# Four graph layers on one core: a fifth raw slot, an earlier start, and row sums counted in other sweeps

## The chip, the cores and the metric

The kernel runs on one core of a Trainium2 chip. The metric is the device time in microseconds (us); three runs of the kernel before gave 1611.01, 1612.65 and 1615.08 us, a median of 1612.65 us.

Engine names as the profile has them: PE is TensorE's matmul part and PEld its weight load, DVE is VectorE, ACT is ScalarE, POOL is GpSimd, SP is SyncE (here it only issues transfers).

## The reference

`x` is a 4096 x 128 matrix of node features and `adj` a 4096 x 4096 matrix `A` of edge weights, both fp32. Four layers follow one another, each with a residual and a layer norm:

```python
u, v = x, ...
for _ in range(3):
    v = mlp_uv(A @ u)          # three dense 128x128 layers, each with bias and leaky relu
    u = mlp_vu(A @ v)          # (the last u is not needed)
x = layernorm(x + v)
A_hat = A + I;  d = rowsum(A_hat);  A_norm = A_hat / sqrt(d_i) / sqrt(d_j)
x = layernorm(x + (A_norm @ x) @ W1.T + b1)
x = layernorm(x + relu(A_norm @ (x @ W2) + b2))
x = layernorm(x + (A.T @ x) / colsum(A))
```

So there are eight products with the big matrix, one after the other: five for the MLP layer, then one each. The normalisations need the row sums and the column sums of `A`.

## The kernel before

**Sweeps.** Each of the eight products is a *sweep*. `A` is cut into 8 x 8 blocks of 512 x 512 floats (1 MB each); block (i, j) multiplies block j of the sweep's operand into block i of its result, which collects in one of four PSUM banks `acc`. All of `A` doesn't fit into the core's memory, so blocks are streamed: 368 loads of 1 MB. There are fewer than 8 x 64 = 512, because in most sweeps a block that has been loaded is used twice, for the sweep that runs and, into the banks `part`, for the one after (a *double*); a *single* is used once. Sweep 0 takes result block 0 with its 8 blocks, then row 1, and so on; rows are in pairs (0,1), (2,3), (4,5), (6,7), and in row i the blocks of the own pair and of later ones are singles, those of the earlier pairs doubles. Odd sweeps go through the rows the other way round. Where a sweep begins there is an *opening*, some ten singles, whose order is written out by hand in the table `OPENING`; they fill the time in which the last results of the sweep before go through their dense layers. Sweeps 6 and 7 (the last convolution and the last layer) share nothing: all their blocks are singles. This order (the list `USES`) is the same in both kernels.

**One block's path.** SP issues the load of block n into one of four *raw slots* (`raw`, L405), as soon as block n-4 has been read by everyone. A block is worked in two halves, called *granules*. For each granule ACT rounds the values to fp32r, which writes `mat_hi` (L453), and DVE subtracts to get the rest, `mat_lo` (L559); both go to one of five *split slots*, which is free once PE has used the granule five places earlier. PE then makes three matmuls for each of the granule's two strips (L811, L812, L813), high by high, low by high, high by low. In some places of sweeps 5 and 6 a block is used *natively*, in fp32 straight from the raw slot (L807), which holds the raw slot until PE is done.

**Counting.** Row and column sums of `A` come from the same blocks during sweeps 0 to 3. For each granule that `is_counted` picks, POOL adds its two strips to `row_sums` (L425, two instructions), and ACT does its rounding in two pieces with an accumulating output (L457) in place of one (L453). The raw slot is free only when POOL has added too (L403). Each granule is counted once: 128 granules, 32 in each of the four sweeps. Of the blocks inside a pair (load.i // 2 == load.j // 2), one half is counted in each of two sweeps.

**Tails.** When a result block is complete, its *tail* follows: it is moved from PSUM to `out_t` (by DVE with the other sweep's part added, L579, or by ACT, L479), goes through dense matmuls (L708, L718) with leaky relus on ACT (L497) into `act_t`, and becomes the operand of the next sweep, again as a high and a low part (`u_hi`, `u_lo`, L506 and L647). From sweep 4 on there is a layer norm in it, all small operations on DVE. In sweep 4 these use two more buffers, `pre_t` and `act_n`.

**What sets the order.** Every engine runs its own list in order. The lists come from one loop over t, the number of the granule use; the tables `TENSOR_PLACES`, `SCALAR_PLACES` and `VECTOR_PLACES` say how many uses after a tail's last matmul each of its steps stands. A granule's rounding stands at the t at which its split slot becomes free. So a step that waits holds up everything behind it on its engine.

**Start and end.** ACT issues the load of the first dense weight `w`, SP that of block 0 of x transposed and then the first block of `A`. PE multiplies each block of x by that weight (L746, which the code calls `first_operand`) before sweep 0 can use it. ACT issues the loads of the constants between its first granules (L467 to L471). Just before load 72, at the opening of sweep 1, SP loads x again for the residual, in two transfers of 1 MB (L394). At the end POOL stores each result block (L439).

## Time and profile before

| | |
|---|---|
| median of three runs | 1612.65 us |
| the profiled execution's own time | 1611.6 us |
| its span, from the first to the last instruction | 1609.5 us |
| PE busy | 1556.8 us, 97% |
| DVE busy | 1208.9 us, 75% |
| ACT, POOL busy | 929.8 us, 58%; 512.7 us, 32% |
| moved by DMA | 394 MB, 245 GB/s on average |
| mean granted clock of TensorE | 0.995 of full speed |

The table is from the page. A busy share says how long an engine worked, not whether anybody waited for it. The waits of PE are in another view, which names for each idle stretch what ended it. A matmul of 512 columns is listed as 0.39 us long but the next begins 0.23 us after it: they are pipelined, and it is the distance of the starts that counts. At the lower of TensorE's two clocks (1.2 instead of 2.4 GHz) this distance is 0.43 us.

### The profile page before, as it was taken

How to read it: one execution, taken by the hardware profiler on the slowest of the kernel's cores; microseconds unless marked ns; L12 is line 12 of the kernel's file. 1: busy time of each engine (PE TensorE's matmuls, PEld its weight loads, DVE VectorE, ACT ScalarE, POOL GpSimd, SP SyncE). 2: the span in 40 equal slices, each digit the busy share in tenths (PEclk: the TensorE clock that was granted, in tenths of full speed). 3: DMA queues.
4: the chain of work that ended last, by engine and by line, in shares of the span. 5: the costliest groups of instructions: out<-in, count | busy, mean ns of one | idle time of the engine just before them, and what ended most of it. 6: DMA issues, size and time to landing. Idle time of an engine off the chain costs nothing.

```text
span 1609.5 us, 19289 instructions
## 1 busy us (share of the span) xinstructions
PE 1556.8 (97%) x6856; PEld 1241.6 (77%) x6856; DVE 1208.9 (75%) x1545; ACT 929.8 (58%) x1423; POOL 512.7 (32%) x286
## 2 busy tenths in 40 slices
PE   7999999999999999999999999999999999999997
PEld 6788887678876788878888778876888766777775
DVE  6988775875658755687665787669875679999998
ACT  5775655755557555575553564555545535667774
POOL 2155755575554937449372000001000011000000
PEclk9999999999999999999999999999999999999999
DMA  9977655864557545575555565556666588899995
GB/s 344 352 287 262 215 207 201 309 222 158 207 189 279 212 165 205 205 288 195 182 200 183 186 239 201 210 183 237 236 219 219 185 320 332 325 329 366 369 363 210
DMA packets 56172, 394.19 MB, mean 245 GB/s; under 512 B 6416, under 2 KB 7056, under 8 KB 8720
## 3 DMA queue, kind: packets, MB, share of 16 engines
q1 hardware_dynamic: 54432, 390.09, 66.9%
q0 software_dynamic: 640, 2.10, 0.3%
q8 instruction: 56, 0.92, 0.2%
q10 hardware_dynamic: 1008, 0.79, 0.1%
q14 instruction: 36, 0.29, 0.1%
HBM read 390.86 MB, written 2.10 MB: 244 GB/s over the span
## 4 chain that ended last, share of the span: by engine, by line
PE 76%; DVE 15%; DMA 5%; ACT 2%; issue 2%; ACTq 0%; POOL 0%; DVEq 0%; SPq 0%
PE acc L811 15%; PE acc L813 14%; PE acc L812 14%; DVE mat_lo L559 11%; PE part L811 8%; PE part L813 8%; PE part L812 8%; DMA raw<-stream 4%; PE tail L708 3%; PE tail L718 2%; ACT mat_hi L453 2%; PE acc L807 1%; DVE sum_n L605 1%; PE tail L728 1%; DVE stats L616 1%
## 5 line engine op out<-in xcount | busy, mean ns | idle before, releaser
L559 DVE TENSOR_TENSOR mat_lo<-raw,mat_hi 128x1024 fp32r<-128x1024 f32 x716 | 998.0, 1427 | 348.9 <-ACT mat_hi L453 245.8
L453 ACT ACTIVATE mat_hi<-raw 128x1024 fp32r<-128x1024 f32 x588 | 609.0, 1056 | 340.1 <-PE part L813 204.8
L811 PE MATMUL acc<-mat_hi,u_hi 128*128 128x512 f32 x1432 | 585.7, 409 | 22.1 <-DVE mat_lo L559 19.7
L425 POOL TENSOR_TENSOR row_sums<-row_sums,raw 128x512 f32<-128x512 f32 x256 | 480.0, 1875 | 373.0 <-DMA raw<-stream 351.6
L813 PE MATMUL acc<-mat_hi,u_lo 128*128 128x512 f32 x1432 | 559.4, 391 | 0.0
L812 PE MATMUL acc<-mat_lo,u_hi 128*128 128x512 f32 x1432 | 558.7, 390 | 0.0
L811 PEld LDWEIGHTS acc<-mat_hi,u_hi 128*128 128x128 f32 x1432 | 269.6, 188 | 104.5 <-issue 49.0
L812 PEld LDWEIGHTS acc<-mat_lo,u_hi 128*128 128x128 f32 x1432 | 269.9, 188 | 63.2 <-issue 11.5
L813 PEld LDWEIGHTS acc<-mat_hi,u_lo 128*128 128x128 f32 x1432 | 269.3, 188 | 57.4
L811 PE MATMUL part<-mat_hi,u_hi 128*128 128x512 f32 x576 | 236.7, 411 | 0.0
L812 PE MATMUL part<-mat_lo,u_hi 128*128 128x512 f32 x576 | 225.5, 391 | 0.0
L813 PE MATMUL part<-mat_hi,u_lo 128*128 128x512 f32 x576 | 225.5, 391 | 0.0
L457 ACT ACTIVATE mat_hi<-raw 128x512 fp32r<-128x512 f32 x256 | 159.0, 623 | 87.7 <-PE part L813 77.5
L419 POOL TENSOR_TENSOR raw<-raw,ident 128x512 f32<-128x512 f32 x16 | 24.5, 1531 | 478.7 <-DMA raw<-stream 478.7
L812 PEld LDWEIGHTS part<-mat_lo,u_hi 128*128 128x128 f32 x576 | 108.8, 189 | 26.3 <-issue 5.3
L811 PEld LDWEIGHTS part<-mat_hi,u_hi 128*128 128x128 f32 x576 | 108.7, 189 | 26.2 <-issue 5.3
L813 PEld LDWEIGHTS part<-mat_hi,u_lo 128*128 128x128 f32 x576 | 108.8, 189 | 23.1
L439 POOL DMA_DIRECT2D out_blocks<-sum_n x8 | 4.5, 559 | 241.6 <-DVE sum_n L639 241.6
L708 PE MATMUL tail<-act_t,w 128*128 128x512 f32 x144 | 74.8, 600 | 2.6 <-ACT act_t L497 2.6
L497 ACT ACTIVATE act_t<-out_t,b_mlp 128x512 f32<-128x512 f32 x24 | 17.4, 724 | 73.8 <-DVE out_t L579 73.8
L497 ACT ACTIVATE act_t<-tail,b_mlp 128x512 f32<-128x512 f32 x72 | 48.6, 675 | 17.3 <-PE tail L708 17.3
L457 ACT ACTIVATION_READ_ACCUMULATOR mat_hi<-raw 128x1 f32 x256 | 48.0, 187 | 0.0
(71 smaller groups left out, 586.5 us busy)
## 6 DMA issues: line engine op xcount, KB each, us to landing
raw<-stream SPq DMA_DIRECT2D x368, 1024.0 KB, 5.0
x_res<-stream SPq DMA_DIRECT2D x8, 256.0 KB, 9.4
x_res<-stream SPq DMA_DIRECT2D x2, 1024.0 KB, 8.1
out_blocks<-sum_n POOLq DMA_DIRECT2D x8, 256.0 KB, 6.6
w<-weights ACTq DMA_DIRECT2D x1, 448.0 KB, 7.0
b_rows<-row_biases ACTq DMA_DIRECT2D x3, 64.0 KB, 7.1
w<-weights ACTq DMA_DIRECT2D x1, 64.0 KB, 5.3
ident<-constants ACTq DMA_DIRECT2D x1, 64.0 KB, 6.7
```

What stands on the lines that cost most here:

```text
L419: nc.gpsimd.tensor_tensor(diagonal_squares(load), diagonal_squares(load), over_tiles(ident[:]), ALU.add).then_inc(diagonal_added, 1)
L425: nc.gpsimd.tensor_tensor(row_sums[:, here], row_sums[:, here], raw_of(g)[:, t * BLOCK:(t + 1) * BLOCK], ALU.add).then_inc(row_added, 1)
L453: nc.scalar.activation(mat_hi[:, split_slot(g), :], raw_of(g), ACT.Copy).then_inc(hi_done, 1)
L457: done = nc.scalar.activation(mat_hi[:, split_slot(g), t * BLOCK:(t + 1) * BLOCK], raw_of(g)[:, t * BLOCK:(t + 1) * BLOCK], ACT.Copy, accu ...
L497: nc.scalar.activation(act_t[n % 2][:], source[:], ACT.Prelu, bias=b_mlp[:, bias:bias + 1], alpha=LEAK).then_inc(act_ready[k], 1)
L559: nc.vector.tensor_tensor(mat_lo[:, split_slot(g), :], raw_of(g), mat_hi[:, split_slot(g), :].bitcast(f32), ALU.subtract).then_inc(lo_done, 1)
L605: done = nc.vector.scalar_tensor_tensor(sum_n[n % 2][:, tile(c)], natural[:, tile(c)], scale[:, jt:jt + 1], b_rows[:, 2, :] if kind == CON ...
L708: nc.tensor.matmul(where[:], w[:, (tail.sweep % 2) * 3 + k, :], act_t[n % 2][:], start=True, stop=True).then_inc(dense_done[k - 1], 1)
L718: done = nc.tensor.matmul(where[:, tile(c)], act_t[n % 2][:, tile(c)], w[:, layer, :], start=True, stop=True)
L811: nc.tensor.matmul(target[:], high[:, tile(jt)], hi, start=start, stop=False)
L812: nc.tensor.matmul(target[:], high[:, tile(jt)], lo, start=False, stop=False)
L813: done = nc.tensor.matmul(target[:], low[:, tile(jt)], hi, start=False, stop=stop)
```

## The change

The edits, in the order in which a block meets them:

1. `RAW_SLOTS` is 5. The room comes from `act_t`, `pre_t` and `act_n`, which are gone: the leaky relus write `out_t` in place, and the steps of sweep 4 use `sum_n`. In turn `out_t` is held until the tail's last dense matmul has read it (the wait on `natural_done`).
2. SP issues the first weight's load itself, ahead of x. The first block comes in two transfers of half a megabyte, and x's block 1 between them.
3. DVE clears `out_t[0]`, and PE makes three matmuls of 512 columns on it before anything else; their result is not used.
4. `is_counted`: blocks inside a pair are counted whole, rows 4 to 7 in sweep 0 and rows 0 to 3 in sweep 1. Before, they were counted by halves in sweeps 0 and 2 or 1 and 3. Counted granules by sweep are now 40, 40, 24, 24.
5. x for the residual comes by blocks of 256 KB, each ahead of every second load from load 192 on (in sweep 4), not in one piece before load 72.
6. The last result block is stored by SP, the other seven by POOL.
7. `w` is split once into a high and a low part at t = 14, one more instruction on ACT and one on DVE, of 768 columns each. Nothing reads the parts, since `SPLIT_DENSE` is False; so also `SCALAR_NORMALISES` is empty.

```diff
-RAW_SLOTS = 4
+RAW_SLOTS = 5
-X_RES_LOAD = 72
+X_RES_AFTER = 8
+WARM_UP = 3
+SPLIT_DENSE = False
+SCALAR_NORMALISES = ()
+X_RES_LOADS = [FIRST_LOAD + 2 * k for FIRST_LOAD in [[x.phase for x in LOADS].index(KINDS.index(MLP_LAST)) + X_RES_AFTER]
+               for k in range(BLOCKS)]
 def is_counted(g):
     ...
     if load.i // 2 == load.j // 2:
-        return load.phase == 2 * (load.j % 2) + half
+        return load.phase == (0 if load.i >= BLOCKS // 2 else 1)
-        act_t = [sb(f"act_t{k}", [P, BLOCK]) for k in range(2)]
-        pre_t = sb("pre_t", [P, BLOCK])
-        act_n = sb("act_n", [P, BLOCK])
+            sp.dma_start(w[:, 0, :], weights[:, 0, :]).then_inc(weight_loaded, 16)
             for n, load in enumerate(LOADS):
-                if n < BLOCKS:
+                if n < BLOCKS and n != 1:
+                    load_x_transposed(n)
+                if n in X_RES_LOADS:
+                    k = X_RES_LOADS.index(n)
+                    if k == 0:
+                        sp.wait_ge(x_natural, BLOCKS)
+                        sp.wait_ge(dense_done[1], FIRST_NORMED)
+                    sp.dma_start(x_res[:, cols(k)], stream[k // TILES, :, cols(k % TILES)]).then_inc(x_loaded[k], 16)
...
+                if n == 0:
+                    sp.dma_start(raw[:, 0, 0:GRANULE], stream[where, :, 0:GRANULE]).then_inc(first_half_loaded, 16)
+                    load_x_transposed(1)
...
+            sp.wait_ge(normed, len(TAILS) - FIRST_NORMED)
+            sp.dma_start(out[TAILS[-1].i, :, :], sum_n[TAILS[-1].n % 2][:]).then_inc(last_stored, 16)
...
-            act.dma_start(w[:, 0, :], weights[:, 0, :]).then_inc(weight_loaded, 16)
+                if t == WEIGHTS_SPLIT:
+                    act.wait_ge(constants_loaded, CONSTANTS)
+                    act.wait_ge(x_natural, BLOCKS)
+                    nc.scalar.activation(w_hi[:], w[:, 0:6, :], ACT.Copy).then_inc(w_hi_ready, 1)
...
+            nc.vector.memset(out_t[0][:], 0.0).then_inc(warm_set, 1)
...
                     if tail.has_part:
-                        if n >= 2 and TAILS[n - 2].kind in (MLP_U, MLP_LAST):
-                            dve.wait_ge(act_ready[0], n - 1)
-                        elif n >= 2:
+                        if n >= 2:
                             dve.wait_ge(natural_done, n - 1)
...
+            pe.wait_ge(warm_set, 1)
+            for _ in range(WARM_UP):
+                nc.tensor.matmul(part[0][:], out_t[0][:, tile(0)], out_t[0][:], start=True, stop=True)
             first_operand(0)
```

SP's list at the start of the program, before:

```order
L389 DMA x_res<-stream 128x512
L405 DMA raw<-stream 128x2048
L389 DMA x_res<-stream 128x512
L405 DMA raw<-stream 128x2048
L389 DMA x_res<-stream 128x512
L405 DMA raw<-stream 128x2048
```

and now:

```order
L445 DMA w<-weights 128x128
L443 DMA x_res<-stream 128x512
L465 DMA raw<-stream 128x1024
L443 DMA x_res<-stream 128x512
L468 DMA raw<-stream 128x1024
L468 DMA raw<-stream 128x2048
L443 DMA x_res<-stream 128x512
L468 DMA raw<-stream 128x2048
```

The weight stands first, the first block is in two pieces with x's second block between them, and with five slots SP also gets to one more block before it has to wait for a slot.

ACT's list at the opening of sweep 1, loads 70 to 76; a `mat_hi` row with `col_sums` is a counted granule, two pieces each, one without is a granule that isn't. Before:

```order
L453 ACTIVATE mat_hi<-raw 128x1024 x2
L497 ACTIVATE act_t<-out_t,b_mlp 128x512
L453 ACTIVATE mat_hi<-raw 128x1024
L457 ACTIVATE mat_hi,col_sums<-raw 128x512 x2
L453 ACTIVATE mat_hi<-raw 128x1024
L457 ACTIVATE mat_hi,col_sums<-raw 128x512 x2
L497 ACTIVATE act_t<-tail,b_mlp 128x512
L497 ACTIVATE act_t<-out_t,b_mlp 128x512
L453 ACTIVATE mat_hi<-raw 128x1024 x3
L497 ACTIVATE act_t<-tail,b_mlp 128x512
L453 ACTIVATE mat_hi<-raw 128x1024 x2
L497 ACTIVATE act_t<-tail,b_mlp 128x512
```

and the same place now, from load 71 on:

```order
L565 ACTIVATE out_t<-out_t,b_mlp 128x512
L524 ACTIVATE mat_hi,col_sums<-raw 128x512 x4
L520 ACTIVATE mat_hi<-raw 128x1024 x2
L565 ACTIVATE out_t<-tail,b_mlp 128x512
L565 ACTIVATE out_t<-out_t,b_mlp 128x512
L524 ACTIVATE mat_hi,col_sums<-raw 128x512 x6
L565 ACTIVATE out_t<-tail,b_mlp 128x512
L524 ACTIVATE mat_hi,col_sums<-raw 128x512 x4
L565 ACTIVATE out_t<-tail,b_mlp 128x512
```

The tail's steps stand where they stood; the granules of loads 71, 73, 74 and 75 are now all counted, by POOL too, and those of load 72 no more.

## Rows read from the trace of the kernel before

**Rows 1.** PE's waits, whole span: who for whom, us in total, times, longest.

```profile
PE acc L811 <- DVE mat_lo L559: 19.7, 32, 1.5
...
PE tail L746 <- DMA w<-weights: 6.0, 1, 6.0
```

**Rows 2.** The chain over the first 20 us: start, us, what.

```profile
0.74 5.26 DMA w<-weights
...
6.04 2.09 PE tail L746 x8
...
10.00 2.08 DVE mat_lo L559
...
12.22 0.76 PE acc L811
```

**Rows 3.** PE's timeline, 13 to 42 us: start, us, instruction, idle before.

```profile
13.64 0.63 PE L811 MATMUL acc<-mat_hi,u_hi 128*128 128x512 f32 x1
14.06 0.63 PE L812 MATMUL acc<-mat_lo,u_hi 128*128 128x512 f32 x1
...
16.49 1.06 PE L746 MATMUL tail<-w,x_res 128*128 128x128 f32 x8
...
41.80 0.47 PE L811 MATMUL acc<-mat_hi,u_hi 128*128 128x512 f32 x1 [0.60 <-DVE mat_lo L559]
```

**Rows 4.** Line L559 alone, over 130 to 147 and 99 to 107 us.

```profile
L559 DVE TENSOR_TENSOR mat_lo<-raw,mat_hi x9: 1226/2308/2321, 129.2 to 146.0; 128x1024 fp32r<-128x1024 f32 x9
...
L559 DVE TENSOR_TENSOR mat_lo<-raw,mat_hi x6: 1220/1225/1226, 99.4 to 106.6; 128x1024 fp32r<-128x1024 f32 x6
```

**Rows 5.** POOL's timeline, 95 to 155 us.

```profile
129.85 21.84 POOL L425 TENSOR_TENSOR row_sums<-row_sums,raw 128x512 f32<-128x512 f32 x10 [7.22 <-DMA raw<-stream]
```

**Rows 6.** Sweep 0, rows 4 to 7: busy PE, PEld, DVE, ACT, POOL.

```profile
118.00:265.00 147.00, 147.00 (x651) 119.48 (x650) 111.68 (x69) 83.41 (x150) 97.30 (x51) 1.00 0.65 230
```

**Rows 7.** DVE's and PE's timelines, 115 to 131 us (sweep 0, row 4).

```profile
115.28 10.70 DVE L559 TENSOR_TENSOR mat_lo<-raw,mat_hi 128x1024 fp32r<-128x1024 f32 x6
...
130.64 0.80 PE L811 MATMUL acc<-mat_hi,u_hi 128*128 128x512 f32 x1
```

**Rows 8.** DVE's and POOL's timelines at the opening of sweep 1.

```profile
302.58 6.12 DVE L559 TENSOR_TENSOR mat_lo<-raw,mat_hi 128x1024 fp32r<-128x1024 f32 x4 [1.73 <-ACT mat_hi L453]
...
311.04 14.61 DVE L559 TENSOR_TENSOR mat_lo<-raw,mat_hi 128x1024 fp32r<-128x1024 f32 x7 [1.74 <-ACT mat_hi L453]
...
301.83 3.52 POOL L425 TENSOR_TENSOR row_sums<-row_sums,raw 128x512 f32<-128x512 f32 x2 [3.80 <-DMA raw<-stream]
```

**Rows 9.** PE's waits at the openings of sweeps 2 and 3 (495:530, 695:722).

```profile
PE acc L811 <- DVE mat_lo L559: 2.6, 3, 1.4
...
PE acc L811 <- DVE mat_lo L559: 1.4, 2, 1.1
```

**Rows 10.** PE's waits over sweep 6 and the start of 7 (1290:1435).

```profile
PE acc L811 <- DVE mat_lo L559: 5.5, 11, 0.9
PE acc L811 <- DVE u_lo L647: 2.2, 1, 2.2
PE tail L728 <- DVE out_t L579: 1.3, 2, 1.0
```

**Rows 11.** DVE's timeline, 1300 to 1330 us.

```profile
1305.78 1.23 DVE L559 TENSOR_TENSOR mat_lo<-raw,mat_hi 128x1024 fp32r<-128x1024 f32 x1 [3.53 <-ACT mat_hi L453]
...
1328.74 1.23 DVE L559 TENSOR_TENSOR mat_lo<-raw,mat_hi 128x1024 fp32r<-128x1024 f32 x1 [2.77 <-ACT mat_hi L453]
```

**Rows 12.** PE's timeline, two tails of sweep 7.

```profile
1482.60 0.66 PE L726 MATMUL tail<-ident,out_t 128*128 128x128 f32 x4 [0.71 <-ACT out_t L479]
...
1553.40 0.65 PE L726 MATMUL tail<-ident,out_t 128*128 128x128 f32 x4 [1.31 <-ACT out_t L479]
```

**Rows 13.** The window 1431:1436: the last numbers are granted clock, DMA share, GB/s.

```profile
1431.00:1436.00 5.00, 3.98 (x11) 3.19 (x12) 4.37 (x5) 3.69 (x4) 0.00 (x0) 0.66 0.96 311
```

**Rows 14.** The timeline's last instruction, on POOL.

```profile
1606.05 0.54 POOL L439 DMA_DIRECT2D out_blocks<-sum_n  x1 [6.19 <-DVE sum_n L639]
```

More of the change, by code:

```diff
@@ L64, with visits @@
 NATIVE = set()
-def visits(sweep):
+def visits(sweep, served):
     outs = order_of(sweep)
@@ L137 @@
 TAIL = {(x.sweep, x.i): x for x in TAILS}
-_opened = sorted((span[0], s, i) for (s, i, own), span in SPAN.items() if own)
-assert [(s, i) for _, s, i in _opened] == [(x.sweep, x.i) for x in TAILS]
+assert all(TAILS[x.n - ACC_BANKS].done < SPAN[x.sweep, x.i, True][0] for x in TAILS[ACC_BANKS:])
 Part = namedtuple("Part", "n sweep i done")
@@ L202, with splits_dense, dense_splits @@
 COLUMN_DEGREES = TAILS[FIRST_NORMED + BLOCKS + 2].done + 8
+WEIGHTS_SPLIT = HALVES * BLOCKS - 2
 END = len(USES) + 40
+def splits_dense(tail):
+    return SPLIT_DENSE and tail.kind == MLP_U and tail.n % BLOCKS != BLOCKS - 1
+def dense_splits(tail):
+    return sum(splits_dense(x) for x in TAILS[:tail.n + 1])
 def place(places, tail, step):
@@ L790, in _ @@
                     load = use.granule // HALVES
-                    pe.wait_ge(raw_loaded[load % RAW_SLOTS], 16 * (load // RAW_SLOTS + 1))
+                    wait_loaded(pe, use.granule)
                     if load in DIAGONALS:
```

157 lines of the change are left out of this document (111 added, 46 removed).

## The prediction

> **What bounds the kernel now.** I read the busy table first: PE works 97% of the span, so what a change of its cover can give is in PE's waits. Their view [rows 1] is second. The longest sum is 19.7 us for `mat_lo`, in 32 waits of at most 1.5 us, and the longest single wait is 6.0 us for the first weight. All waits of PE together are some 44 us. The third view is the chain over the start [rows 2]: the weight lands at 6.00, the product with x takes 2.09 us, and the first real matmul stands at 12.22. The fourth is PE's timeline [rows 3]: until 15 us the matmuls start 0.42 us apart, later 0.23, so TensorE is at the lower of its two clocks there. The last is the timelines of DVE and POOL side by side, because of one thing that they show.
>
> That thing is the price of counting. Line L559, always the same subtraction of 128x1024, takes 1.23 us while POOL is idle and 2.31 us while POOL adds to `row_sums` [rows 4]; back to back its starts are then 2.25 us apart. POOL's adds run at 21.84/10 = 2.18 us each there [rows 5]. PE takes a granule every 1.36 us in singles (6 x 0.227) and every 2.72 in doubles. So DVE keeps up with doubles in either case, but with singles only while POOL is idle. Counting is hidden where doubles are, and not where singles are.
>
> **The start.** Before: product from 6.04 to 8.13, ACT's first operand and high part, DVE's low part from 10.00 to 12.08, matmul at 12.22 [rows 2]. Now the weight is first in SP's queue and half a block is enough for the first granule. The three warm-up matmuls are of the size of the first two dense layers; at the lower clock I put them at about 1.8 us each, so PE is free at about 6.5, and I take 6.2 for the start of the product, about where it was. What changes is behind it. At the full clock the product takes 1.06 us [rows 3] in place of 2.09. The first granule isn't counted any more, so ACT needs about 0.2 us less and DVE 1.23 [rows 4] in place of 2.08. That is 1.0 + 0.2 + 0.85 = 2.1, less 0.2 for the later start: 1.9 us. Then seven matmuls that started 0.42 apart start 0.23 apart: 1.4 us. The wait of 0.60 at 41.80 [rows 3] came because block 8 was counted just then and DVE's subtraction took 2.25 us; it goes with its restart, 0.7. The sum is 4.0 us. If the clock falls back between the product and the first granule, and the warm-up delays the product by 1 us, 1.0 is left; if weight and x land early too, it is 5.0. The fifth slot has its part in it: PE can only stay ahead if blocks 4 to 9 also come earlier, and SP now issues block 4 without a wait.
>
> **Counting in sweep 0.** From 118 to 265 us POOL is busy 97.3 of 147 us, with 24 granules [rows 6]. Now there are 36 in the same blocks (each of the eight blocks of pairs (4,5) and (6,7) is whole, four had a half and four nothing): 97.3 x 36/24 = 146 us. POOL never rests. DVE's 111.7 us grow by 48.7 x (2.31 - 1.23)/2.31 = 23 to 134, which still fits into 147; what doesn't fit is the four singles at the head of rows 4 and 5. In row 4 DVE had ended the third granule's subtraction at 125.98 and PE took it at 130.64 [rows 7], a lead of 4.7 us. Two granules before it, done while POOL rested (7.22 us of rest [rows 5]), now cost 1.05 more each, leaving 2.6. Then five more single granules cost DVE 11.2 us in the 8.1 in which PE gets to the last of them, and one more costs 0.9 beyond PE's step. 3.1 + 0.9 - 2.6 = 1.4 us, and the same in row 5, where the lead is like it. Rows 6 and 7 have two singles each and need 2.7 us of the lead of 4.7: nothing. I take 2.8 us lost, between 0 and 10 (2.5 a row, in all four, if no lead is left).
>
> **Counting at the opening of sweep 1.** This is the worst place. Before, load 71 and 75 were counted by a half; now 71, 73, 74 and 75 are whole, and 76 as before, so POOL has 10 granules x 4.3 = 43 us of work from 291 on, without the rests that it had (3.80 us before 301.83 [rows 8] and 6.3 behind). DVE's four granules from 302.58 took 6.12 us, and would take 9.0 to 9.1; its seven from 311.04 took 14.61, slow already [rows 8]. Before the first four, two granules lose 2.1 us by load 71's whole count, but three others gain as much, since loads 65 and 69 are not counted. ACT's counted roundings are 0.25 us longer each and two of them stand in the chain; two DVE idle stretches of 1.7 us are behind steps of a tail and stay. So the last of these granules is ready 3.0 + 0.5 + about 1.9 us later (the single granule and the load that before found POOL at rest around 309 to 312) = 5.4. PE waits for each of them already, so all of it is PE's. 5.4 us lost, between 2.0 and 7.5.
>
> The Trainium skill speaks against this part even more. Its page "SBUF — State Buffer", section "Who interferes with whom", says that a VectorE instruction with two inputs in SBUF and a GpSimd instruction that reads SBUF exclude each other for the whole instruction. By that, an alternation would cost the sum of both, about 1.23 + 3.52/2 = 3.0 us a granule [rows 8], and the fourteen granules of this opening about 10 us more. The trace has 2.31 [rows 4], less than that sum, so the measured price stands.
>
> **What counting gives back.** In the openings of sweeps 2 and 3 nothing is counted now (five and four blocks had a half). PE waited there 2.6 and 1.4 us for `mat_lo` [rows 9], once or twice behind subtractions of 2.25 us; part of the 2.6 stands behind a dense step and a restart of 0.08 comes with each wait. With all subtractions at 1.23 DVE is 3 to 6 us further there: I take 2.4 and 1.4 = 3.8 us gained, between 2.5 and 4.5.
>
> **The fifth slot.** Where doubles run, every load lands long before its use. It matters in sweeps 6 and 7: PE waited there 5.5 + 2.2 + 1.3 = 9.0 us [rows 10], none of it directly for a DMA. But DVE has hardly a rest from 1290 on, and its two long ones, 3.53 and 2.77 us, end with roundings that had waited for a block [rows 11]. They stand behind blocks that are used natively and hold their raw slot until PE is done. With one more slot the load that follows is issued 4 to 7 us earlier, so both rests go. What DVE does earlier, PE gets earlier, as long as DVE stays behind, and no more than the five split slots let through. 6.3 us of rest, of which I take 4.0 (0 to 9.0). The window behind the 2.2 us wait shows a clock of 0.66 [rows 13]: 1.7 us more if that wait gets short. In sweep 7 ACT, in its rounding after a late block, comes late to empty the bank at a tail: 1.31 in place of 0.71 us [rows 12]; five tails have 0.00 to 0.60 above the shortest, 1.4 in sum. Gained 1.4 (0 to 1.5).
>
> **Edits at nothing.** The last store: POOL issued at 1606.05 and the span ended 3.5 us later [rows 14]. By SP's hardware queue a megabyte takes 5.0 us at the median, 256 KB less; POOL's own closing step drops out. I take 0, from -1.0 (gain) to +2. The split of `w` costs ACT about 0.8 and DVE about 1.0 us at about 43 us, behind the blocks of row 1, where DVE had 1.6 us of lead and has just gained 1.0; uncovered it is 1.8. The residual by blocks: the first is issued two loads ahead of its use, and the 2 MB at the opening of sweep 1 only made a load late that nobody waited for. SP's wait for the dense steps of sweep 3 stands seven uses behind them. `out_t` is held longer, but PE's last dense step of a tail stands seven or more uses ahead of the end of the next but one: no wait.
>
> **The sum.** 4.0 - 2.8 - 5.4 + 3.8 + 4.0 + 1.4 = 5.0 us gained. The profiled execution took 1611.6, 1.05 below the median of the three runs, and would take 1606.6. Against the median it is 1607.6. A measurement of this kernel can tell about 0.3%, 4.8 us, from no change: the bounds are 1607.8 and 1617.5.
>
> **Rivals.**
> (A) The slot gives everything: DVE gets so far ahead that the 9.0 us of sweep 6 go, the clock doesn't fall there (1.7), and the start gives 5.0. That is 5.0 + 5.0 + 1.7 + 1.0 = 12.7, less 0.7 for restarts counted twice: 1600.6. For it: both rests of DVE end at a late block. Against: from 1355 on DVE has no rest at all, and no slot shortens its work.
> (B) The slot gives nothing, because DVE is the bound in sweeps 6 and 7 and what it gains before is used up by the limit of five split slots. 5.0 - 5.4 = -0.4: 1613.0, no change.
> (C) Slower: POOL, never at rest in sweep 0, costs PE 2.5 us in each of rows 4 to 7 (10.0), the same at the two pairs of singles in sweep 1 (5.0), and 5.4 at its opening: 20.4 against gains of 13.2, 1612.65 + 7.2 = 1619.9. It decides from 18 us of loss on. For it: 146 of 147 us. Against: DVE's 134 us fit, and a lead of 4.7 us stands before each row.
> (D) The warm-up matmuls don't raise the clock in time, and delay the product: the start gives 1.0, 1610.6. It is inside the range.
>
> **Chances.** My forecast with its neighbourhood (1603 to 1612, D in it) has 0.45, 0.27 of it below 1607.8; A 0.25; B 0.19; C 0.11. So faster 0.52, same 0.37, slower 0.11. The range goes from 1600 to 1615.
>
> **What would show it.** The first L811 at about 10.3 and at the full clock; POOL busy from about 115 to 265 without a rest; waits for `mat_lo` at the heads of rows 4 and 5; about 5 us more between the first and the last single of sweep 1's opening; no wait for `mat_lo` at the openings of sweeps 2 and 3; DVE's rests of 3.53 and 2.77 us gone and the waits of 1290 to 1435 at 5 us. I am wrong if the subtraction takes 1.23 us while POOL adds, if PE waits longer in sweep 6, or if the losses in sweeps 0 and 1 pass 12 us.

## The result and the profile after

| | median | executions | ratio to the kernel before, 95% |
|---|---|---|---|
| before | 1613.68 us | 1611.01 to 1615.08 | |
| after | 1594.66 us | 1593.57 to 1596.00 | 0.9882 (0.9867 to 0.9897) |

The changed kernel is 19 us faster, where 5 were forecast, and its time lies below the forecast range of 1600 to 1615 us. The profiled execution of the kernel after took 1593.57 us with a span of 1591.6, so 17.9 us of span are to be found between the two traces. PE's waits over the whole span come first, in answer to [rows 1]: engine, who waited for whom, us in total, times, longest.

```profile
PE acc L921 <- DVE mat_lo L641: 15.6, 24, 1.4
PE tail L832 <- ACT out_t L547: 4.8, 7, 0.7
...
PE part L878 <- DVE out_t L630: 1.5, 1, 1.5
```

L921 and L641 are the former L811 and L559. The waits for `mat_lo` fell from 32 to 24. PE's start, in answer to [rows 2, 3]:

```profile
1.46 4.46 PE L878 MATMUL part<-out_t 128*128 128x512 f32 x6 [1.46 <-DVE out_t L630]
5.76 1.05 PE L852 MATMUL tail<-w,x_res 128*128 128x128 f32 x8
...
9.79 0.47 PE L921 MATMUL acc<-mat_hi,u_hi 128*128 128x512 f32 x1 [1.41 <-DVE mat_lo L641]
10.10 0.39 PE L922 MATMUL acc<-mat_lo,u_hi 128*128 128x512 f32 x1
10.33 0.40 PE L923 MATMUL acc<-mat_hi,u_lo 128*128 128x512 f32 x1
```

The product with x takes 1.05 us in place of 2.09, and the first matmuls already start 0.23 us apart. Sweep 0 from 118 to 265 us, in answer to [rows 6] (busy PE, PEld, DVE, ACT, POOL, then granted clock, DMA share, GB/s):

```profile
118.00:265.00 147.00, 145.76 (x643) 117.66 (x642) 133.44 (x67) 85.77 (x183) 139.46 (x69) 1.00 0.61 223
```

POOL went from 97.3 to 139.5 us (146 were forecast) and DVE from 111.7 to 133.4 (134 were forecast). The opening of sweep 1 on DVE, in answer to [rows 8]:

```profile
283.20 15.41 DVE L641 TENSOR_TENSOR mat_lo<-raw,mat_hi 128x1024 fp32r<-128x1024 f32 x9
...
301.23 7.91 DVE L641 TENSOR_TENSOR mat_lo<-raw,mat_hi 128x1024 fp32r<-128x1024 f32 x4 [2.02 <-ACT mat_hi L524]
...
311.75 14.61 DVE L641 TENSOR_TENSOR mat_lo<-raw,mat_hi 128x1024 fp32r<-128x1024 f32 x7 [2.02 <-ACT mat_hi L524]
```

and on POOL, where the two rests of before are gone:

```profile
289.53 61.92 POOL L492 TENSOR_TENSOR row_sums<-row_sums,raw 128x512 f32<-128x512 f32 x29 [20.86 <-DMA raw<-stream]
```

At the openings of sweeps 2 and 3 the view of waits is empty; [rows 9] had five waits there. Sweep 6 and the start of sweep 7 (1275 to 1420 us), in answer to [rows 10]:

```profile
PE acc L921 <- DVE mat_lo L641: 2.7, 6, 0.7
PE acc L921 <- DVE u_lo L741: 2.2, 1, 2.2
```

Both kernels have the same 1024 uses in the same order, so the best comparison is the start of each use in two traces. The table is worked out from the timelines of PE: how much later (+) or earlier (-) than in the first trace of the kernel before a use starts, in us. The second column is that kernel's start.

```
use           before  after  again   4slots oldcnt both   cold   nocnt  spread hold   last
64            116.58  -3.87  -3.60   -3.66  -1.72  -1.22  -3.02  -2.21  -3.48  -3.70  -3.54
128           210.75  -1.95  -1.68   -3.06  -1.67  -1.30  -1.10  -2.29  -1.60  -1.81  -3.18
188 (opening) 299.26  -2.64  -2.37   -3.64  -1.72  -1.31  -1.79  -2.99  -2.30  -2.50  -3.87
194           312.41   0.71   0.99   -2.90  -0.51  -1.61   1.57  -5.78   1.06  -2.58  -4.15
256           412.80   1.00   1.26   -2.20  -2.32  -2.81   1.85  -9.01   1.34  -2.29  -4.94
316 (opening) 500.68   0.93   1.20   -2.26  -2.38  -2.88   1.78  -9.08   1.27  -2.36  -4.45
384           612.55  -3.43  -2.99   -6.62  -2.71  -4.32  -2.58 -13.44  -3.09  -6.72  -8.76
444 (opening) 700.41  -3.48  -3.04   -6.68  -2.76  -4.37  -2.63 -13.49  -3.14  -6.77  -8.81
512           810.64  -6.20  -5.76   -9.39  -1.09  -3.33  -5.34 -16.21  -5.85  -9.49 -10.85
561           893.82  -7.84  -5.74   -7.77   0.56  -6.58  -5.37 -17.84 -11.73 -11.12 -16.72
832 (sweep 6) 1301.69 -9.19  -6.85   -6.94  -0.64  -5.49  -6.64 -19.05 -11.87 -12.35 -16.76
896 (sweep 7) 1407.50-14.39 -11.43   -4.46  -5.52  -4.00 -11.52 -24.11 -16.31 -17.85 -21.14
1023          1597.89-16.59 -15.14   -6.23  -9.29  -5.76 -15.29 -26.31 -18.56 -19.99 -24.91
```

In the head of the table "before" is the start in the first kernel itself, "after" the changed kernel and "again" the changed kernel once more; the others are the experiments below (four slots, the old counting, both, no warm-up, no counting, spread column sums, POOL held back, and the last one). What a stage won or lost is the difference of two rows of a column. In each experiment "the changed kernel" is the kernel after, with a median of 1594.66 us, and the letters of the theories are those of the expectation just above the result.

### The profile page after: what moved, and what is told of

Its sections match the earlier page's. It is cut to its first block and busy times, and to the rows that moved or that the text cites. A ratio compares the mean times of both kernels' runs of the same rounds, so it can differ in the third digit from the quotient of the medians.

```text
span 1591.6 us, 19318 instructions
## 1 busy us (share of the span) xinstructions
PE 1552.4 (98%) x6862; PEld 1240.9 (78%) x6862; DVE 1223.7 (77%) x1547; ACT 935.5 (59%) x1424; POOL 526.1 (33%) x285
## 5 line engine op out<-in xcount | busy, mean ns | idle before, releaser
L641 DVE TENSOR_TENSOR mat_lo<-raw,mat_hi 128x1024 fp32r<-128x1024 f32 x716 | 1013.1, 1446 | 320.9 <-ACT mat_hi L520 219.6
L492 POOL TENSOR_TENSOR row_sums<-row_sums,raw 128x512 f32<-128x512 f32 x256 | 494.9, 1933 | 347.9 <-DMA raw<-stream 322.1
L921 PE MATMUL acc<-mat_hi,u_hi 128*128 128x512 f32 x1432 | 584.9, 408 | 18.4 <-DVE mat_lo L641 15.6
L921 PEld LDWEIGHTS acc<-mat_hi,u_hi 128*128 128x128 f32 x1432 | 269.4, 188 | 97.6 <-issue 41.9
L921 PE MATMUL part<-mat_hi,u_hi 128*128 128x512 f32 x576 | 236.1, 410 | 0.1
L921 PEld LDWEIGHTS part<-mat_hi,u_hi 128*128 128x128 f32 x576 | 108.4, 188 | 26.6 <-issue 5.3
L807 PE MATMUL tail<-out_t,w 128*128 128x512 f32 x144 | 73.6, 592 | 2.9 <-ACT out_t L565 2.9
L565 ACT ACTIVATE out_t<-out_t,b_mlp 128x512 f32<-128x512 f32 x24 | 17.4, 724 | 71.7 <-DVE out_t L659 71.7
L565 ACT ACTIVATE out_t<-tail,b_mlp 128x512 f32<-128x512 f32 x72 | 48.6, 676 | 16.8 <-PE tail L807 16.5
## 6 DMA issues: line engine op xcount, KB each, us to landing
b_rows<-row_biases ACTq DMA_DIRECT2D x3, 64.0 KB, 12.7
```

The source lines that it names most:

```text
L492: nc.gpsimd.tensor_tensor(row_sums[:, here], row_sums[:, here], raw_of(g)[:, t * BLOCK:(t + 1) * BLOCK], ALU.add).then_inc(row_added, 1)
L565: nc.scalar.activation(out_t[n % 2][:], source[:], ACT.Prelu, bias=b_mlp[:, bias:bias + 1], alpha=LEAK).then_inc(act_ready[k], 1)
L641: nc.vector.tensor_tensor(mat_lo[:, split_slot(g), :], raw_of(g), mat_hi[:, split_slot(g), :].bitcast(f32), ALU.subtract).then_inc(lo_done, 1)
L807: nc.tensor.matmul(where[:], w[:, layer, :], out_t[n % 2][:], start=True, stop=True).then_inc(dense_done[k - 1], 1)
L921: nc.tensor.matmul(target[:], high[:, tile(jt)], hi, start=start, stop=False)
```

## Experiments

### The start

```
-WARM_UP = 3
+WARM_UP = 0
```

> The changed kernel without the three warm-up matmuls. Theory H (they are what raises the clock early): the clock rises at about 15 us in place of 4.75, the product with x takes 2.09 us in place of 1.05, and the matmuls until the rise start 0.42 apart: first real matmul at about 10.6 in place of 9.79, and 2.0 to 2.6 us lost in all, 1597.0 us. Rival Q (weight and first half arrive earlier and that is all): less than 0.5 us lost.

1595.14 us (1594.37 to 1597.43), ratio 0.9893 (0.9876 to 0.9910). This lies between the two theories: the medians differ by 0.5 us, and by use 64 this kernel is 0.85 us behind the first trace of the changed one. The eleven traces at the usual clock that keep the warm-up and the new counting of the first rows have won 3.3 to 4.0 us there, 3.65 on average, and this one 3.0, so the warm-up is worth 0.3 to 1.0 us. PE's first rows of that kernel:

```profile
4.97 2.05 PE L852 MATMUL tail<-w,x_res 128*128 128x128 f32 x8 [4.97 <-DMA x_res<-stream]
...
10.01 0.76 PE L921 MATMUL acc<-mat_hi,u_hi 128*128 128x512 f32 x1
10.57 0.63 PE L922 MATMUL acc<-mat_lo,u_hi 128*128 128x512 f32 x1
```

With the warm-up the clock is up early: without it the product takes 2.05 us, not 1.05, and matmuls start 0.43 apart. But the product could begin at 4.97, and with the warm-up it begins at 5.76, behind it. Of the 3.9 us that the start won, 3.0 are left without the warm-up: they are the earlier weight, the half block and the new counting, and the kernel with the old counting below tells the last of these from the others.

### Slot and counting, one at a time

```
-RAW_SLOTS = 5
+RAW_SLOTS = 4
```

> The changed kernel with four raw slots again, everything else as changed. Theory S (the slot works where blocks are used natively): sweeps 6 and 7 take back the 5.7 and 2.2 us that they gave, and the first rounding behind block 71 at the opening of sweep 1 comes late again, 2.5 us more, so that this opening loses the 5.4 us forecast in place of 3.0; the openings of sweeps 2 and 3 keep their 7.2 us. 1594.7 + 10.4 = 1605 us. Rival C (the gains of sweeps 6 and 7 are the earlier arrival of DVE and not the slot): within 2 us of 1594.7. Rival O (the openings of sweeps 2 and 3 were gained by the slot too): 1612 us, all but the start and the last store given back.

1603.90 us (1598.62 to 1608.19), ratio 0.9944 (0.9923 to 0.9964): 9.2 us worse than the changed kernel. S holds for sweep 6, where this kernel loses 2.5 us against the kernel before and the changed one wins 5.2. In sweep 7 (uses 896 to 1023) it wins 1.8 and the changed one 2.2, but the kernel before and the changed one each have a fall of the clock there that this one lacks, and such a fall costs 1.7 us (below): without it some 0.1 would be won. So S fits there too, but by a single trace; the five with four slots scatter over 3 us in sweep 7. In sweeps 4 and 5 (uses 570 to 832, behind the falls near 880 us) the changed kernel wins 1.1 us and this one 0.1.

The openings of sweeps 2 and 3 win 4.36 and 2.71 us with four slots exactly as with five: O has fallen. But the opening of sweep 1 went the other way than S said: from use 188 to 194 it loses 0.74 us with four slots and 3.35 with five. In sweep 0 (uses 64 to 128) it is the same: 0.60 lost with four slots and 1.92 with five. By use 256 the fifth slot has cost 3.4 us where singles are counted. C (the gains of sweeps 6 and 7 are not the slot's) has fallen as well.

```
-        return load.phase == (0 if load.i >= BLOCKS // 2 else 1)
+        return load.phase == 2 * (load.j % 2) + half
```

> The changed kernel with the pairs counted by halves in sweeps 0 to 3 as before, five slots kept. Theory S: sweep 0 wins back its 1.9 us, the opening of sweep 1 its 3.0, and the openings of sweeps 2 and 3 lose most of their 7.2 us: 2.3 us more, 1597.0 us. If the slot alone also shortens the openings of sweeps 2 and 3 (rival O), the old counting is better than the new: 1590 to 1593 us, and this version beats both kernels.

1599.25 us (1597.94 to 1600.69), ratio 0.9915 (0.9895 to 0.9935): the new counting is worth 4.6 us, not 2.3. With the old one sweep 0 wins back its 1.9 us and the opening of sweep 1 (uses 188 to 256) 4.2, but the opening of sweep 2 (uses 316 to 384) wins 0.33 us in place of 4.36 and that of sweep 3 (444 to 512) loses 1.67 in place of winning 2.72. O has fallen here too. S left out the start: by use 64 this kernel has won 1.7 us, the changed one 3.9. So about half of what the start won is the counting (the first granule and block 8 are counted no more), by one trace. These 2.1 us are what the forecast of 2.3 lacks to 4.6; its other two misses, 1.2 us each, cancel.

> Four slots and the old counting together: what is left of the change is the start, the residual by blocks and the last store. If slot and counting add up, the loss of this kernel against the changed one is the sum of the losses of the two kernels before it: 10.4 + 2.3 = 12.7, 1607.4 us; and start (3.9) and last store (1.3) with the clock (1.6) explain what is left to the kernel before, 6.8 us. If the slot was needed for the start as well (blocks 4 to 9), less than 5 us is left to the kernel before.

1606.82 us (1601.50 to 1610.35), ratio 0.9958 (0.9941 to 0.9974). Slot and counting together are worth 12.2 us; alone, 9.2 and 4.6 make 13.8, so they add up within 2 us. The 6.8 us that are left to the kernel before are the forecast's number, but not by its terms: the start has 1.2 of them in the trace, not 3.9, and 3.3 stand at the falls of the clock (uses 512 to 561).

The next kernel makes no additions by POOL at all and leaves the row degrees out. SP's wait for them ahead of a load is gone too, so the edit takes away both what POOL does to DVE and what it does to the loads:

```
-                if is_counted(g):
+                if False:
                     here = cols(LOADS[load].i)
```

> The changed kernel without POOL's additions to row_sums; this leaves the row degrees out of the output, and the two-part roundings of ACT on counted granules stay. Theory P (what counting costs is DVE's subtraction at 2.3 in place of 1.2 us, wherever singles run): sweep 0 wins 1.9 us behind use 64, the opening of sweep 1 wins the 3.6 us that it has over its own length without waits and the 3 us of waits that the kernel before had there as well, and nothing else moves: 1594.7 - 7 = 1587.5 us. Rival D (the openings are bound by the arrival of the loads, whose issue waited for the counts): the subtractions take 1.23 us but the waits stay, and less than 3 us are won: 1592 us or more.

1583.23 us (1582.84 to 1583.69), ratio 0.9816 (0.9801 to 0.9831). P's mechanism fits, and more is won than it said: 11.4 us. Most of it stands at one place: from use 188 to 256 this kernel wins 6.02 us against the kernel before, where the changed one loses 3.64. Counting costs 9.7 us in that opening, and 2.0 in sweep 0 (uses 64 to 128: -2.21 to -2.29 against -3.87 to -1.95). At the start this trace is 1.7 us behind for another reason: PE waited 2.1 us for a block of x. In the opening PE has no wait, against D, and DVE's four subtractions take

```profile
297.39 4.72 DVE L639 TENSOR_TENSOR mat_lo<-raw,mat_hi 128x1024 fp32r<-128x1024 f32 x4 [2.02 <-ACT mat_hi L522]
```

4.72 us in place of 7.91. Of all its 716 subtractions 710 are under 1.26 us long and 3 between 2.25 and 2.35; with counting some 525 and 100 are.

### Why five slots lose more at the opening of sweep 1

```
                 if is_counted(g):
+                    if g == HALVES * 71:
+                        pool.wait_ge(lo_done, SPLIT_RANK[g - 1] + 1)
```

> The changed kernel, in which POOL waits with the count of load 71, the first counted one of sweep 1's opening, until DVE has subtracted the block before it; loads and slots stay as changed. Theory K (the fifth slot lands load 71 earlier, so POOL begins it earlier and slows the subtractions of loads 69 and 70, on which PE waits next; with four slots this opening lost 0.7 us against the kernel before between uses 188 and 194, with five 3.35): held back, the opening wins 2 us, 1592.7 us. Rival M (what POOL doesn't do there it does later, and the subtractions behind are slowed for as much longer): the uses behind 194 lose what those ahead of it win, 1594.7 us.

1590.20 us (1590.03 to 1590.88), ratio 0.9861 (0.9845 to 0.9876): 4.5 us less than the changed kernel by the medians, and 3.4 us in that opening (uses 188 to 256) by the traces. K holds: where the changed kernel loses 3.35 us from use 188 to 194, this one loses nothing (-2.50 to -2.58). The one line's instructions in the changed kernel, just ahead of use 189 (count, shortest/median/longest in ns, first and last start):

```profile
L641 DVE TENSOR_TENSOR mat_lo<-raw,mat_hi x3: 2304/2312/2316, 291.8 to 296.3; 128x1024 fp32r<-128x1024 f32 x3
```

and with POOL held, where the last three of the five are the same granules:

```profile
L643 DVE TENSOR_TENSOR mat_lo<-raw,mat_hi x5: 1224/1226/1226, 288.6 to 294.0; 128x1024 fp32r<-128x1024 f32 x5
```

The whole group of nine subtractions, 15.41 us long in the changed kernel, is

```profile
283.35 11.91 DVE L643 TENSOR_TENSOR mat_lo<-raw,mat_hi 128x1024 fp32r<-128x1024 f32 x9
```

and POOL runs like this (up to the end of the window at 325 us):

```profile
295.39 31.06 POOL L494 TENSOR_TENSOR row_sums<-row_sums,raw 128x512 f32<-128x512 f32 x15 [26.58 <-DVE mat_lo L643]
```

It starts 5.9 us later, and from use 194 to 256 either kernel loses the same 0.3 us (M is wrong): the subtractions behind use 194 were slow in either case, since POOL works through them all.

### What a wait costs

```
+                if t in SHAKES:                       # 16 uses of sweep 4, PE
+                    pe.wait_ge(shaken, SHAKES.index(t) + 1)
+                if t in SHAKES:                       # POOL
+                    pool.wait_ge(use_done, t + 1)
+                    nc.gpsimd.memset(shake_t[:], 0.0).then_inc(shaken, 1)
```

> The changed kernel with 16 added waits of PE in sweep 4, where it has none: after every fourth use PE waits until POOL has seen the use end and has set one column of an unused buffer. Theory W (a wait costs more than the view of waits lists, since the ends of matmuls are modelled late and the first matmul after a wait starts slower): the span grows by the listed idle of the 16 waits plus 0.24 us each, 3.8 us above the listed sum. Rival L: the span grows by the listed idle alone, within 1 us. The size of one listed wait is not known; I put it between 0.2 and 1.0 us, so 1601 to 1615 us.

1601.24 us (1597.54 to 1605.39), ratio 0.9930 (0.9909 to 0.9951). The medians are 6.6 us apart. The view lists 3.6 us of idle, in fifteen of the sixteen waits (0.22 us for most), so L forecast 3.6 and W 7.4: W holds. One of the sixteen:

```profile
856.28 0.39 PE L928 MATMUL part<-mat_lo,u_hi 128*128 128x512 f32 x1
856.50 0.39 PE L929 MATMUL part<-mat_hi,u_lo 128*128 128x512 f32 x1
857.11 0.50 PE L927 MATMUL acc<-mat_hi,u_hi 128*128 128x512 f32 x1 [0.22 <-POOL shake_t L504]
857.44 0.39 PE L928 MATMUL acc<-mat_lo,u_hi 128*128 128x512 f32 x1
```

The view lists 0.22 us of idle. But the three starts from 856.50 to 857.44 span 0.94 us, where undisturbed ones span 2 x 0.227 = 0.45: 0.49 us are lost by then, and a few hundredths more at the next starts. Against the changed kernel the first six handshakes moved the uses by 3.16 us (from use 497 to 556), 0.53 each. So one of these waits costs what is listed and 0.31 us more. I take this surcharge for every wait of PE, which is an estimate. By it, all waits behind use 64 (33.4 us in 45 before, 25.8 in 33 after) explain 7.6 + 12 x 0.31 = 11.3 us; the table has 12.7, of which 1.7 is a fall of the clock: 11.0.

### The clock's falls

```
-                    if tail is DEGREE_TAIL:
-                        third = {"dense2": 0, "dense3": 11, "natural": 22}[step]
-                        sum_degrees(third, 10 if step == "natural" else 11)
+                if 0 < t - DEGREE_TAIL.done <= NODE_TILES // 4:
+                    sum_degrees(4 * (t - DEGREE_TAIL.done - 1), 4)
```

> The changed kernel with the 64 passes of one column over row_sums spread over eight uses, four column sums behind each, in place of 11, 11 and 10 at three places; the chain that makes the degrees starts one use later. Theory F (the falls of the clock at 870 to 890 us, one to four by execution and 1.7 us each, come from these bunches, in which TensorE streams almost nothing): no fall is left there, the time is 1.7 to 3.4 us shorter and the executions lie closer together: 1592.2 us. Rival G (falls come wherever a long wait stands, here the waits for the dense steps): one or two falls stay, 1594.7 us.

1591.53 us (1589.43 to 1592.47), ratio 0.9866 (0.9851 to 0.9880): 3.1 us less. F holds. Windows of the changed kernel (columns as above, the third number from the end is the granted clock):

```profile
875.00:878.50 3.50, 3.50 (x27) 3.28 (x27) 1.23 (x1) 0.80 (x2) 0.00 (x0) 1.00 0.28 115
878.60:882.00 3.40, 3.40 (x9) 2.67 (x8) 1.23 (x1) 1.63 (x3) 0.00 (x0) 0.50 0.00 0
```

and of the one with spread sums:

```profile
873.00:892.00 19.00, 19.00 (x116) 16.54 (x115) 9.80 (x10) 10.79 (x12) 0.00 (x0) 1.00 0.64 225
```

In the window at 0.50, matmuls start 0.43 us apart: half the work of 3.4 us, so 1.7 us are lost behind a bunch of one-column matmuls. The fourteen traces with the bunches have one to four such stretches of 3.4 us between 868 and 895 us, the five with spread sums none. Not every fall comes from there: nine of the nineteen traces have one between 1408 and 1432 us, where PE waits 2.2 us for `u_lo`, and it stays with spread sums (at 1415 us in this kernel). The other ten have that same wait and no fall; what decides it stays open.

> The kernel before with the column sums spread over eight uses, and nothing else of the change. Theory F: the falls of the clock at 870 to 890 us go here too, where the profiled execution had two; 1613.5 us - 3.1 = 1610.4 us, and it is independent of the change. Rival: the falls of the kernel before hang on its other waits there (2.0 us for a dense step at 890), one stays, less than 2 us won.

1610.37 us (1606.12 to 1612.66) against 1612.72, ratio 0.9984 (0.9973 to 0.9995): 2.4 us won, and no fall near 880 us: F holds here too, and this gain is independent of the change.

### The last store, and the residual

```
-            sp.dma_start(out[TAILS[-1].i, :, :], sum_n[TAILS[-1].n % 2][:]).then_inc(last_stored, 16)
+            pool.dma_start(out[TAILS[-1].i, :, :], sum_n[TAILS[-1].n % 2][:]).then_inc(last_stored, 16)
```

> The changed kernel with its last store issued by POOL, as the kernel before had it, in place of SP. Theory T (the queue makes the end): the 1.3 us that the stretch behind the last use won are lost again, last use to span end 11.6 in place of 10.3 us, 1596.0 us in all. Rival N (they came from the last tail's steps and not from the store): 10.3 us there and 1594.7 in all.

1596.32 us (1594.70 to 1597.92), ratio 0.9886 (0.9866 to 0.9907). The medians are 1.7 us apart, with executions that overlap. T holds in the trace: from the start of the last main matmul to the span's end it takes 10.4 us (before 10.5, after 9.2). The row that answers to [rows 14], first after, then this kernel, whose span ends at 1596.1:

```profile
1589.20 0.34 SPq L471 DMA_DIRECT2D out_blocks<-sum_n  x1
```

```profile
1592.73 0.54 POOL L505 DMA_DIRECT2D out_blocks<-sum_n  x1 [7.62 <-DVE sum_n L733]
```

From the issue to the end are 2.4 us by SP's queue and 3.4 by POOL's; before it was 3.5.

```
-                if n in X_RES_LOADS: ...      # one block ahead of every second load
+                if n == 72: ...               # all eight ahead of load 72
```

> The changed kernel with the residual loaded in one go ahead of load 72, as the kernel before had it, in place of one block ahead of every second load of sweep 3. Theory R (two more megabytes at the opening of sweep 1 only make a load late that nobody waits for): no use moves by more than 0.3 us there, 1594.7 us. Rival V (they are part of what the opening of sweep 1 costs, since SP's queue stands behind them): load 72 lands some 5 us later, and as it still has 10 us until its rounding, DVE's subtractions are not later, but POOL begins load 73 later: the opening wins or loses up to 2 us.

1595.73 us (1594.76 to 1597.64), ratio 0.9888 (0.9866 to 0.9911). (The changed kernel loads these blocks in sweep 4, not in sweep 3 as the expectation has it.) From use 188 to 194 this kernel loses 4.30 us and the changed one 3.35, and five more traces with its counting and slots 3.35 to 3.37: 0.95 us are lost, which is V rather than R, though the medians (1.1 us apart) can't tell it.

### Second traces

> The kernel before once more, for a second trace. Theory X (part of the 17.9 us is what any two executions differ by, in the clock's falls and in sweep 6, where kernels with one and the same code there differed by 1.6 us): another count of falls, and sweeps 6 and 7 differ by 1 to 2 us from the first trace. Rival Y (the trace repeats): stages within 0.3 us, the same three falls.

> The changed kernel once more, for a second trace: by theory X another count of falls, sweep 6 at 4 to 5.7 us of gain against the first trace of before; by rival Y 5.2 us there and two falls at 878.56 and 1417.87 again.

The spans are 1611.4 and 1593.1 us. X holds. The kernel before had one fall near 890 us in place of two and one at 1554 in place of 1432, and in sweep 6 (uses 832 to 896) it was 3.4 us slower than in its first trace. Its waits from 1290 to 1435 in the second trace:

```profile
PE acc L811 <- DVE mat_lo L559: 6.8, 11, 1.3
PE tail L728 <- DVE out_t L579: 2.6, 2, 1.6
PE acc L811 <- DVE u_lo L647: 2.1, 1, 2.1
```

11.5 us in place of the 9.0 of [rows 10]. The four other traces with four slots lost 2.5, 1.5, 3.4 and 2.1 us in sweep 6 against the trace that the forecast was made from; thirteen with five slots won 3.8 to 5.5 (the one with a clock of 0.946, below, is left out). That first trace was the fastest of the five with four slots in sweep 6, and the slot is worth some 6.6 us there by the means. The second trace of the changed kernel has two falls near 880 us and none at 1418.

### Towards a better version

```
-        return load.phase == (0 if load.i >= BLOCKS // 2 else 1)
+        return load.phase == {(2, 3): 2, (3, 2): 3, (4, 5): 3}.get((load.i, load.j), 0 if load.i >= BLOCKS // 2 else 1)
```

> The changed kernel with three of the eight pair blocks moved out of the two places that lose: block (4,5) from sweep 0 to the opening of sweep 3, block (2,3) from the opening of sweep 1 to that of sweep 2, block (3,2) to that of sweep 3. Theory P: row 4 of sweep 0 wins 0.9 of its 1.4 us, the opening of sweep 1 wins 2 of its 3.6, and the openings of sweeps 2 and 3, which have no wait now, give back less than 1 us together: 1592.5 us. Rival E (the openings have no room: the kernel before counted five and four granules there and lost 4.5 and 2.8 us by it, 0.8 a granule): the two openings lose 0.8 x 6 = 4.8 us, 1596.5 us.

1593.02 us (1592.78 to 1593.32), ratio 0.9877 (0.9862 to 0.9891). P holds in sweep 0 (0.4 us lost between uses 64 and 128 in place of 1.9) and in sweep 1 (2.5 won), and nothing is lost in sweep 2. But 2.6 are lost in sweep 3, 2.1 of them in uses 452 to 462, around those of block (3,2) (454 and 455), the last single ahead of the doubles, and none at (4,5) (436, 437). PE's waits there (690 to 725 us), where the changed kernel has none:

```profile
PE acc L921 <- DVE mat_lo L641: 1.4, 3, 0.6
```

Three waits of 1.4 us in all and 3 x 0.31 make 2.3 of the 2.6. It matters where in an opening a granule is counted.

> The column sums spread over eight uses, and three pair blocks counted elsewhere: (2,3) and (3,2) in the opening of sweep 2 and (4,5) as the third block of the opening of sweep 3. The kernel with (3,2) at the end of the opening of sweep 3 lost 2.5 us there, at the uses of that block. Theory P: sweep 0 and the opening of sweep 1 win 1.3 and 2.5 us, the opening of sweep 3 loses nothing, that of sweep 2 loses 0 to 1.6 us for four granules, and the spreading is worth 3.1: 1588.6 us, faster than both kernels. Rival E (every counted granule in an opening costs 0.8 us wherever it stands): 4.8 us are lost in the two openings, 1592.6 us.

1588.44 us (1587.51 to 1594.34), ratio 0.9846 (0.9822 to 0.9869), as P said. Its trace is of an execution with a mean clock of 0.946, and isn't read here.

> The kernel with moved pairs and spread column sums, and besides the blocks above the diagonal counted in sweeps 1 and 3 with the parity exchanged, so that load 76, the first behind the singles of sweep 1's opening, is not counted and 77 and 78 are. Theory P (POOL's queue behind the singles is what makes the last five subtractions slow): the opening of sweep 1 wins another 2 us, at uses 199 to 206: 1586.6 us. Rival U (the last subtractions are slow by load 75's own count): within 0.5 us of the kernel without the exchange.

1587.55 us (1585.82 to 1588.62), ratio 0.9833 (0.9810 to 0.9855). The medians differ by 0.9 us, which doesn't tell P from U, but the traces do. From use 188 to 206 this kernel loses 0.70 us against the kernel before, and the first candidate, which counts the same there but for the exchange, 1.26: 0.56 us are won, close to U's 0.5 and not 2. P's place was wrong too: the exchange wins 1.5 us in uses 194 to 199 and loses 1.25 in 199 to 206, where P had its gain.

> Moved pairs with exchanged parity, spread column sums, and POOL held at load 71 until the block before it is subtracted. Theory K: between uses 188 and 194 the kernel with the first two lost 2.65 us against the kernel before, and with the hold it loses nothing there, so 1587.6 - 2.6 = 1585.0 us, the fastest of all. Rival M: with the moved pairs POOL has only two counted blocks in the opening, and what is late there is ACT and the tail; then less than 1 us is won, 1587 us.

1585.99 us (1584.32 to 1587.81), ratio 0.9823 (0.9803 to 0.9843), the fastest of all: 8.7 us below the changed kernel, 28 below the one before. Against the kernel without the hold it is 2.8 us earlier at use 194, as K had it, and 1.7 at use 256: the hold gave 1.1 back, so the two remedies overlap.

## Why the prediction was wrong, step by step

The steps from the first pair of traces, by uses (0 to 64, 64 to 128, and so on):

| step | forecast | measured |
|---|---|---|
| start | +4.0 | +3.9 |
| counting in sweep 0 | -2.8 | -1.9 |
| counting at the opening of sweep 1 | -5.4 | -3.0 (uses 128 to 256) |
| openings of sweeps 2 and 3 | +3.8 | +7.1 |
| slot, sweeps 6 and 7 | +5.4 | +7.4 |
| falls of the clock near 880 us | 0 | +1.6 |
| sweeps 4 and 5 | 0 | +1.4 |
| last store | 0 | +1.3 |
| sum | 5.0 | 17.9 |

Most of the mechanisms were the forecast's; the sizes were off, and nearly all to the same side. The step that failed most is how it turned waits into time: it took a wait of PE at its listed idle, with 0.08 us or nothing for what the next matmuls lose, and the handshakes measure 0.31 us beside the idle. Twelve waits fewer behind use 64 are 3.7 us by that. The other terms that were wrong follow one by one.

**The start** came out right in sum, not in its terms: the warm-up was taken to be worth some 2.4 us (product 1.0, later matmuls 1.4) and is worth 0.3 to 1.0, because without it the product starts at 4.97, not at 6.2. The counting was taken at 1.75 us of it (0.85 and 0.2 at the first granule, 0.7 at block 8) and is worth 2.1 by one trace. The weight and the half block were taken at nothing and have the rest. That the sum of 4.0 meets 3.9 is luck.

**Counting in sweep 0** is as reasoned in row 4, which lost 1.5 us; row 5 lost 0.45 and not 1.4. With four slots row 4 loses 0.7 and row 5 nothing, so part of it is the fifth slot's, which the forecast didn't have.

**At the opening of sweep 1** the price of a subtraction beside POOL was right (2.31 us). The Trainium skill's "SBUF — State Buffer", section "Who interferes with whom", has the contention of a VectorE instruction with two inputs in SBUF and a GpSimd instruction that reads SBUF as an exclusive lock. The forecast made 3.0 us a pair of that, and this was a wrong reading of the rows and not of the page: the addition that it took at 3.52/2 = 1.76 us ran beside subtractions. Alone it takes 1.3 us: in the trace of the kernel before, thirteen of them touch no work of DVE and take 1.28 to 1.30 us. Here are two together; DVE begins its next subtraction at 478.94:

```profile
477.11 2.65 POOL L425 TENSOR_TENSOR row_sums<-row_sums,raw 128x512 f32<-128x512 f32 x2 [2.61 <-DMA raw<-stream]
```

One after the other they would take 1.23 + 1.3 = 2.5 us, and the trace has subtractions 2.25 apart and additions 2.18. So the two engines come close to taking turns, and both slow down: the subtraction from 1.23 to 2.31, the addition from 1.3 to 2.18.

Three things about the place were wrong. The forecast had load 71 counted where it was, and it begins earlier by the fifth slot: three subtractions at 2.31 in place of 1.23 are 3.2 us, which the hold wins back (3.4). The four granules that took 6.12 us were forecast at 9.0 to 9.1 and took 7.91. And the 1.9 us for a rest of POOL at 309 to 312 didn't come: the last seven subtractions took 14.61 us before and after. The opening lost 3.6 us (uses 188 to 256) where 5.4 were forecast; the 3.0 of the table hold 0.7 that were won ahead of it, where the kernel before had a wait of 0.4.

**The openings of sweeps 2 and 3** failed by the largest amount, 3.3 us. The forecast summed the idle time that the view of waits lists, and took about 0.08 us a wait for the restart. It also left out the waits for a dense step there (0.6 and 0.3 us, once each). With both, the opening of sweep 2 has 3.2 + 4 x 0.31 = 4.4 us (4.4 were won) and that of sweep 3 has 1.7 + 3 x 0.31 = 2.6 (2.7). That counting and not the slot gained them is shown by the kernels with four slots and with the old counting.

**The slot.** Its mechanism in sweep 6 came true: DVE's rests of 3.53 and 2.77 us are gone (the longest is now 1.4), and the waits of that stretch fell from 9.0 to 4.9 us, where the forecast had 5. What failed is again the price: seven of the fourteen waits went with them, and 4.1 + 7 x 0.31 = 6.3 us by that estimate, where the uses of the stretch (825 to 912) won 5.9. By sweeps it gave 5.2 in sweep 6 in place of 4.0, and 2.2 in sweep 7 in place of 1.4. Rival A was further off: 4.9 of its 9.0 us of waits stayed, and the fall of the clock too. The base was one fast execution besides: against a usual one the slot gives 1.9 us more.

**What was at nothing.** The last store is 1.3 us, of which the queue is 1.1 (3.5 to 2.4 from issue to end). The fall of the clock that went missing is chance: the second trace of the changed kernel has two there. Of the 1.4 us in sweeps 4 and 5, 1.1 are the slot's: from use 570 to 832 twelve traces with five slots (without the one at 0.946 and the one with handshakes) won 0.8 to 1.1 against the first trace of before, and the other four with four slots lie between 0.15 won and 0.25 lost. The split of `w` cost nothing that shows: from use 10 to 30 the changed kernel wins 0.9 us, and from there to use 64 it stays within 0.05.

Rival B (the slot gives nothing) fell by the kernel with four slots, and C (slower) by sweep 0, where PE lost 1.9 us and not 10. D was half right: the warm-up gives little, but not for the reason that D had, since the clock was up in time, and the start still gave 3.0 us without it.

## What to carry to other kernels

Sum a wait at its listed idle plus what the next starts lose; here that surcharge (0.31 us) was larger than the idle that a handshake lists (0.22), and leaving it out made the forecast of the openings too small. When a buffer is added, ask also which *other* reader now begins earlier, and what it disturbs: holding that reader back for one block won 3.4 us without giving up the slot. A base of one profiled execution carries its luck; a second trace of the same kernel showed 3.4 us in a single sweep, where the whole error was 12.9.

## What was not expected of the hardware

One-column matmuls in bunches of 20 to 22 passes (2.3 to 2.5 us) were followed by falls of TensorE's granted clock to half, 1.7 us lost each, one to four by execution in fourteen traces; with eight passes at a time five traces had none. A DVE subtraction of 128x1024 beside POOL's additions takes 2.31 us, and 1.23 alone: in each of the eighteen traces with counting 518 to 543 of the 716 lie under 1.26 us and 80 to 111 between 2.25 and 2.35, and without counting 710 and 3. A store of 256 KB issued by POOL ended the program 3.4 to 3.5 us after its issue, one by SP 2.4.
